# Cross-attention value products in parts of 2, 2 and 3 query tiles instead of 4 and 3

**Profile.** The page is one execution under the profiler, slowest core; times in us unless marked ns, Lnnn a source line. Parts: engine busy times, 40 slices in busy tenths (PEclk is TensorE's granted clock), DMA queues, the critical chain, the costliest instruction groups (busy, mean ns, idle before and its releaser), DMA issues. The chain is left out here.

```text
span 1586.6 us, 30516 instructions
## 1 busy us (share of the span) xinstructions
PE 1556.5 (98%) x9077; PEld 1397.7 (88%) x9077; DVE 1195.8 (75%) x2408; ACT 993.8 (63%) x2363; POOL 986.7 (62%) x992
## 2 busy tenths in 40 slices
PE   8999999999999999999999999999999999789999
PEld 6889898989998999989898989898989989679998
DVE  5786868677777777677767686868777787589999
ACT  4666666666665666665666666666666666455555
POOL 4675766666666666665756575766666574465555
PEclk9999999999999999999999999999999999889999
DMA  5110011111111111011111100011111110432321
GB/s 147 40 46 33 34 37 39 39 39 39 39 39 39 39 39 39 19 39 39 39 39 39 38 32 32 34 38 39 39 39 39 39 40 1 117 75 69 69 59 57
DMA packets 29457, 71.05 MB, mean 45 GB/s; under 512 B 3056, under 2 KB 21200, under 8 KB 29424
## 3 DMA queue, kind: packets, MB, share of 16 engines
q1 hardware_dynamic: 29424, 70.64, 14.2%
HBM read 69.65 MB, written 0.97 MB: 45 GB/s over the span
## 5 line engine op out<-in xcount | busy, mean ns | idle before, releaser
L339 POOL TENSOR_SCALAR probs<-probs,small 128x500 f32<-128x500 f32 x672 | 448.0, 683 | 456.6 <-DVE small L620 444.3
L530 ACT ACTIVATE probs<-S,small 128x500 f32<-128x500 f32 x672 | 450.0, 674 | 424.9 <-DVE small L633 424.9
L608 DVE TENSOR_TENSOR pT_lo<-turned,pT_hi 125x512 fp32r<-125x512 f32 x672 | 441.5, 685 | 222.6 <-ACT pT_hi L544 222.5
L631 DVE TENSOR_REDUCE small<-S 128x1 f32<-128x500 f32 x672 | 449.8, 678 | 100.3 <-PE S L359 100.2
L544 ACT ACTIVATE pT_hi<-turned 125x512 fp32r<-125x512 f32 x672 | 376.7, 601 | 44.9 <-PE turned L395 42.6
L395 PEld LDWEIGHTS turned<-ident,probs 128*125 128x125 f32 x2688 | 327.4, 187 | 13.1 <-issue 1.4
L395 PE MATMUL turned<-ident,probs 128*125 128x128 f32 x2688 | 331.5, 272 | 1.2 <-DVE pT_lo L608 1.2
L378 PE MATMUL Ups<-pT_hi,ctx_hi 125*128 125x512 f32 (+1 forms) x768 | 282.2, 367 | 0.9 <-issue 0.8
L357 PE MATMUL S<-ctxT_hi,A_hi 128*128 128x500 f32 x672 | 279.5, 416 | 1.7 <-POOL A_lo L274 1.7
L380 PE MATMUL Ups<-pT_hi,ctx_lo 125*128 125x512 f32 (+1 forms) x768 | 279.6, 364 | 0.0
L379 PE MATMUL Ups<-pT_lo,ctx_hi 125*128 125x512 f32 (+1 forms) x768 | 279.4, 364 | 0.0
(11 more groups left out here) (152 smaller groups left out, 1683.2 us busy)
## 6 DMA issues: line engine op xcount, KB each, us to landing
raw<-ctxT SPq DMA_DIRECT2D x32, 750.0 KB
raw<-ctx SPq DMA_DIRECT2D x32, 750.0 KB
weight<-expert_weights SPq DMA_DIRECT2D x31, 224.0 KB, 3.3
gu_raw<-guT SPq DMA_DIRECT2D x8, 384.0 KB, 3.7
weight<-expert_weights SPq DMA_DIRECT2D x12, 168.0 KB, 3.2
weight<-expert_weights SPq DMA_DIRECT2D x16, 112.0 KB, 2.8
d_raw<-dT SPq DMA_DIRECT2D x8, 192.0 KB, 3.5
x1T<-xT SPq DMA_DIRECT2D x1, 896.0 KB, 8.1
```

Source lines behind the costliest of these rows:

```text
L339: nc.gpsimd.tensor_scalar(pr[:, c], pr[:, c], rec_sum[:, n % 2:n % 2 + 1], 1.0, ALU.mult, ALU.mult).then_inc(norm_done, 1)
L530: nc.scalar.activation(probs[n % 2][:, t * THIRD:t * THIRD + THIRD], S[:, t, 0:THIRD], ACT.Exp, bias=neg_max[:, n % 2:n % 2 + 1], accum_ou ...
L608: nc.vector.tensor_tensor(pT_lo[half][:, c, r], turned[q][0:KP, :, :], pT_hi[half][:, c, r].bitcast(F32), ALU.subtract).then_inc(lo_done, 1)
L631: nc.vector.tensor_reduce(part_max[:, t:t + 1], S[:, t, 0:THIRD], AX.X, ALU.max).then_inc(pmax_done, 1)
```

**Timings so far.**

| what | value |
|---|---|
| runs | 1591.83 us median of 3 (1589.93 to 1592.98) |
| span of the profiled execution (its time outside the profile isn't recorded) | 1586.6 us |
| PE busy | 1556.5 us (98%) |
| PE weight loads (PEld) | 1397.7 us (88%) |
| DVE busy | 1195.8 us (75%) |
| ACT busy | 993.8 us (63%) |
| POOL busy | 986.7 us (62%) |
| PE busy from 300 to 1200 us, in the attention | 899.9 of 900 us, clock granted in full (1.00) |
| the three groups of value products (lines 378 to 380) | 282.2, 279.4 and 279.6 us |
| data moved | 71.05 MB, mean 45 GB/s |

**Task.**

```python
x = x + xattn(layernorm(x), ctx)      # x: 32 x 56 x 128, ctx: 32 x 1500 x 128
y = ffn(layernorm(x))                 # top 2 of 8 experts and a shared one
return x + y
# xattn: 16 heads of 64
q, k, v = x @ Wq.T, ctx @ Wk.T, ctx @ Wv.T
attn = softmax(q @ k.T * 64 ** -0.5)
out = (attn @ v) @ Wo.T + bo
```

**Modification.** The seven tiles of a batch go into parts of 2, 2 and 3 tiles. The transposed probabilities of all parts rotate through two buffers of three tiles, in place of one of four and one of three. The value products of the parts are laid into other steps. The context is split in steps 0 and 1 of a batch, the transposed context of the next batch in steps 2 and 3, the projected queries in step 4; the loads of `raw` change places accordingly. The projections move from steps 3 to 6 of a pair to steps 6 to 9, the output product from step 7 to step 4. `PV_AT` maps a step of a batch to the part and the chunks of the context (12 of 125 rows) that its value products take; steps 0, 1 and 2 finish the batch before.

```diff
-HALF_TILES = (4, 3)
+PART_TILES = (2, 2, 3)
...
+PT_COLS = max(PART_TILES) * 128
...
-PV_AT = {5: (0, range(0, 3)), 6: (0, range(3, 6)), 0: (0, range(6, 9)), 1: (0, range(9, 12)),
-         2: (1, range(0, 4)), 3: (1, range(4, 8)), 4: (1, range(8, 12))}
+PV_AT = {3: (0, range(0, 6)), 4: (0, range(6, 12)), 5: (1, range(0, 4)), 6: (1, range(4, 8)), 0: (1, range(8, 12)),
+         1: (2, range(0, 6)), 2: (2, range(6, 12))}
...
             sp.wait_ge(raw_free, 1)
+            load(0)
+            sp.wait_ge(raw_free, 2)
             load_T(1)
-            sp.wait_ge(raw_free, 2)
-            load(0)
             with sp.Fori(1, B - 1) as b:
                 sp.wait_ge(raw_free, 2 * b + 1)
+                sp.dma_start(raw[0:KP, :], ctx[bass.ds(b, 1)].rearrange("a (p c) d -> (a p) (c d)", c=KC)).then_inc(raw_loaded, 16)
+                sp.wait_ge(raw_free, 2 * b + 2)
                 sp.dma_start(raw[:, 0:M], ctxT[bass.ds(b + 1, 1)].rearrange("a d m -> (a d) m")).then_inc(raw_loaded, 16)
-                sp.wait_ge(raw_free, 2 * b + 2)
-                sp.dma_start(raw[0:KP, :], ctx[bass.ds(b, 1)].rearrange("a (p c) d -> (a p) (c d)", c=KC)).then_inc(raw_loaded, 16)
...
+                if i == 0:
+                    pool.wait_ge(raw_loaded, 16 * (2 * b + 2))
+                    held(pv_done, PARTS * (b - 1))
                     round_hi(ctx_hi[u][:], raw[0:KP, :].rearrange("p (c d) -> p c d", c=KC))
-                if i == 4:
-                    pool.wait_ge(pool_hi, his + 3)
+                if i == 1:
+                    pool.wait_ge(pool_hi, 3 * b + 2)
                     rest_lo(ctx_lo[u][:], raw[0:KP, :].rearrange("p (c d) -> p c d", c=KC), ctx_hi[u][:]).then_inc(ctx_split, 1)
                     pool.wait_ge(ctx_split, b + 1)
                     pool.sem_inc(raw_free, 1)
+                if not last_batch:
+                    if i == 2:
+                        split_T_hi(b + 1, nu, 2 * b + 3)
+                    if i == 3:
+                        split_T_lo(nu, 3 * b + 3)
+                        pool.wait_ge(ctxT_split, b + 2)
+                        pool.sem_inc(raw_free, 1)
+                    if i == 4:
+                        split_A(k + u, nu, 3 * b + 4)
...
-                half, chunks = PV_AT[i]
-                m = n if i >= 5 else n - TILES
+                part, chunks = PV_AT[i]
+                m = n if i >= 3 else n - TILES
...
-                last_tile = TILES * b + (3 if half == 0 else 6)
+                last_tile = TILES * b + PART_AT[part] + PART_TILES[part] - 1
+                f = PARTS * u + part
+                buf = f % 2
...
-                        need(pe, U_copied[1 - half], b if half == 0 else b + 1)
+                        need(pe, U_copied, PARTS * b + part)
                     if c % CQ == 0 or c == chunks[0]:
                         pe.wait_ge(lo_done, 3 * last_tile + c // CQ + 1)
-                    out = Ups[:, 0:HALF_TILES[half] * P]
-                    nc.tensor.matmul(out, ctx_hi[u][:, c, :], pT_hi[half][:, c, :], start=(c == 0), stop=False)
-                    nc.tensor.matmul(out, ctx_hi[u][:, c, :], pT_lo[half][:, c, :], start=False, stop=False)
-                    mm = nc.tensor.matmul(out, ctx_lo[u][:, c, :], pT_hi[half][:, c, :], start=False, stop=(c == KC - 1))
+                    w = PART_TILES[part] * P
+                    out = Ups[:, 0:w]
+                    nc.tensor.matmul(out, ctx_hi[u][:, c, :], pT_hi[buf][:, c, 0:w], start=(c == 0), stop=False)
+                    nc.tensor.matmul(out, ctx_hi[u][:, c, :], pT_lo[buf][:, c, 0:w], start=False, stop=False)
+                    mm = nc.tensor.matmul(out, ctx_lo[u][:, c, :], pT_hi[buf][:, c, 0:w], start=False, stop=(c == KC - 1))
...
-                if 3 <= n <= 6 and not no_next(k):
-                    if first(k) and n == 3:
-                        pe.wait_ge(x_copied, TT // 4 + 1)
-                    project(k + 1, n - 3)
-                if n == 7 and not first(k):
+                if 6 <= n <= 9 and not no_next(k):
+                    project(k + 1, n - 6)
+                if n == 4 and not first(k):
                     output(k - 1)
 
-            turns(pe, step, 8)
+            turns(pe, step, 5)
```

More of the change, by code:

```diff
@@ L39 @@
 THIRD = M // 3
-HALF_TILES = (4, 3)
+PART_TILES = (2, 2, 3)
+PARTS = len(PART_TILES)
+PART_AT = [sum(PART_TILES[:g]) for g in range(PARTS)]
+PART_OF = [g for g, n in enumerate(PART_TILES) for _ in range(n)]
+PT_COLS = max(PART_TILES) * 128
 PAIRS = B // 2
@@ L155, in attention @@
         bo_col = small[:, 14:15]
-        half_a_bytes = 2 * KC * HALF_TILES[0] * P * 4
+        pT_bytes = 2 * 2 * KC * PT_COLS * 4
         with ExitStack() as start:
@@ L168, in attention @@
             used = 4 * (2 * HEADS * P + 2 * TT * D + TT * (6 + 2 + 1 + 1) + 1)
-            sb(start, "pad", [P, (half_a_bytes - used) // 4])
+            sb(start, "pad", [P, max(0, pT_bytes // 2 - used) // 4])
             wv_sb, wo_sb = (sb(start, n, [DH, HEADS, P]) for n in ("wv_sb", "wo_sb"))
-        pT_hi, pT_lo = zip(*([sb(st, f"pT_{part}{h}", [KP, KC, HALF_TILES[h] * P], F32R) for part in ("hi", "lo")]
+        pT_hi, pT_lo = zip(*([sb(st, f"pT_{part}{h}", [KP, KC, PT_COLS], F32R) for part in ("hi", "lo")]
                              for h in range(2)))
@@ L184, in attention @@
         t_ready, hi_done, lo_done = sem("t_ready"), sem("hi_done"), sem("lo_done")
-        pv_done, U_copied = sem("pv_done"), [sem("UA_copied"), sem("UB_copied")]
+        pv_done, U_copied = sem("pv_done"), sem("U_copied")
         A_made, A_copied = sem("A_made"), sem("A_copied")
@@ L224, in tile_of, with part_of @@
             return exists, k * STEPS + m, m % TILES, k * 2 + m // TILES
-        def half_of(i):
-            return (0, i) if i < HALF_TILES[0] else (1, i - HALF_TILES[0])
+        def part_of(i):
+            return PART_OF[i], i - PART_AT[PART_OF[i]]
         @block.sync
@@ L371, in values @@
                         pe.wait_ge(ctx_split, b + 1)
-                        if first(k) and half == 0:
+                        if first(k) and part == 0:
                             pe.wait_ge(F_copied, HEADS // 4)
-                        need(pe, U_copied[1 - half], b if half == 0 else b + 1)
+                        need(pe, U_copied, PARTS * b + part)
                     if c % CQ == 0 or c == chunks[0]:
                         pe.wait_ge(lo_done, 3 * last_tile + c // CQ + 1)
-                    out = Ups[:, 0:HALF_TILES[half] * P]
-                    nc.tensor.matmul(out, ctx_hi[u][:, c, :], pT_hi[half][:, c, :], start=(c == 0), stop=False)
-                    nc.tensor.matmul(out, ctx_hi[u][:, c, :], pT_lo[half][:, c, :], start=False, stop=False)
-                    mm = nc.tensor.matmul(out, ctx_lo[u][:, c, :], pT_hi[half][:, c, :], start=False, stop=(c == KC - 1))
+                    w = PART_TILES[part] * P
[3 more added lines that the diff above has]
+                    mm = nc.tensor.matmul(out, ctx_lo[u][:, c, :], pT_hi[buf][:, c, 0:w], start=False, stop=(c == KC - 1))
                 if chunks[-1] == KC - 1:
@@ L404, in project @@
                     pe.wait_ge(A_copied, AEV * k + j)
+                else:
+                    need(pe, y_copied, k - 1)
                 bank = start_banks[j] if first(k) else misc
@@ L413, in output @@
             def output(k):
-                pe.wait_ge(A_copied, AEV * (min(k + 2, PAIRS - 1) if isinstance(k, int) else k + 2) + AEV)
-                pe.wait_ge(U_copied[0], 2 * k + 2)
-                pe.wait_ge(U_copied[1], 2 * k + 2)
+                pe.wait_ge(A_copied, AEV * (min(k + 1, PAIRS - 1) if isinstance(k, int) else k + 1) + AEV)
+                pe.wait_ge(U_copied, PARTS * (2 * k + 2))
                 for h in range(HEADS):
@@ L453, in step @@
                             mm.then_inc(x_turned, 1)
[L454 to L459, removed]
+                if first(k) and n == 0:
+                    pe.wait_ge(loaded_vo, 32)
+                    products(0, Ups, wv_sb, wo_sb, F_made)
+                if first(k) and n == 1:
+                    pe.wait_ge(F_copied, 1)
+                    products(1, Ups, wv_sb, wo_sb, F_made)
+                    pe.wait_ge(x_copied, TT // 4 + 1)
+                    products(2, misc, wv_sb, wo_sb, F_made)
+                if first(k) and n == 2:
+                    pe.wait_ge(F_copied, 2)
+                    products(3, Ups, wv_sb, wo_sb, F_made)
                 values(k, n)
                 turn(k, n)
-                if 3 <= n <= 6 and not no_next(k):
-                    if first(k) and n == 3:
-                        pe.wait_ge(x_copied, TT // 4 + 1)
-                    project(k + 1, n - 3)
-                if n == 7 and not first(k):
+                if 6 <= n <= 9 and not no_next(k):
+                    project(k + 1, n - 6)
+                if n == 4 and not first(k):
                     output(k - 1)
-            turns(pe, step, 8)
+            turns(pe, step, 5)
         @block.scalar
```

(47 more changed lines are left out.)

**Effect.**

| kernel | runs | profiled execution | its span |
|---|---|---|---|
| before | 1590.88 us median (1589.31 to 1592.98) | | 1586.6 us |
| after | 1626.25 us median (1624.80 to 1628.23) | 1628.23 us | 1626.3 us |

The account below looks back on a forecast made before the run. PE was taken to set the pace in the attention, running matmuls without a gap. From 1591.8 us, 12 for a new wait at chunk 4 less 2 back at the ends gave 1602 us, between 1592 and 1612.

Parts of the forecast that it names:

- The work stays: PE in the attention: its matmul work was to cost the same, 256 columns taken at 0.1155 us, with weight loads still hidden.
- 36 matmuls a part then cost what they did: Value products: a part's matmuls of 256 columns, at 0.1155 us each, were to take as long as before.
- The wait at chunk 4: Value products in step 3: PE waits for DVE's quad 1 of part 0's last tile; 0.38 us a batch, 12 us in all.
- Two microseconds back at the ends: First batch and tail: values start two steps sooner and fewer are left for the tail, saving 2 us.
- The late load of ctxT as the upper end: Context's transposed half, loaded one step ahead of its split: just fits; a transfer like the other load's 8 us costs over 1 us a batch.
- The other side: Strongest way to a faster result: DVE's quad 1 comes before PE reaches chunk 4, no wait, 1588.5 us; faster had chance 0.08.

**Why the prediction was wrong.**

The forecast was 1602 us, from 1592 to 1612, slower with a chance of 0.79; measured are 1626.25 us. The direction holds, the size doesn't.

- **The work stays: held for the matmuls, failed for the steps.** The step that failed is that the prediction counted one new wait of PE, at chunk 4, and put nothing for a wait at the transposes. It took 256 columns at 0.1155 us; they come 0.1135 to 0.118 us apart, so the same products cost nearly the same. With all matmuls of the change kept and only laid evenly over the steps the kernel took 1594.12 us, 4.2 more than the kernel before. But "36 matmuls a part then cost what they did" looked at a part and not at a step. Before, 9 matmuls of 512 and 12 of 384 columns made every step 2.08 us of value products. The change makes it 2.08 us in two steps of a batch, 3.12 in two and 1.38 in three. This was to be seen in the diff with the prices that the prediction had worked out, and it wasn't looked for.
- **The short steps are the main cause, 25.6 of the 38.9 us that 16 pairs make in the profile.** In the steps with 1.38 us PE comes to the transposes 3.5 us into the step instead of 4.2. They write three PSUM banks, four transposes (a quad) each. The second and third quad may not overwrite their banks before VectorE has made the lo parts (what rounding leaves over) from them, which it ends at 3.78 and 4.38 us, because it puts two of its three lo parts behind the maxima; PE's weight loads for these quads are now due at about 3.8 and 4.3 us. Nothing in the long steps gives the loss back, since PE sets their length (6.47 us: 2.12 of scores, 3.12 of value products, 1.23 of transposes). The transposes and what follows them take 25.96 us a pair instead of 24.36: 1.31 us a pair is the wait of the transposes, and 0.29 comes at the turn of the loop. Moving chunks alone so that three steps of a batch have 1.39 us, in the kernel before with its old parts, took it from 1589.97 to 1611.26 us.
- **The wait at chunk 4: the right mechanism.** In step 3 PE takes the fifth of the twelve context chunks, chunk 4, ahead of the lo part that it needs: without a wait it would be there 3.5 us into the step in one batch of a pair and 3.7 in the other, and VectorE ends that part at 3.78, as the prediction had it. The wait was put at 0.38 us a batch, 12 us; the trace has 0.46 us in the first case and 0.25 in the second, 11 us over 16 pairs. In the first case about 0.17 us lie behind VectorE's end, where the prediction had put 0.10; that two unequal waits come near the price of one is partly luck. Put back alone into the evenly laid kernel, at 0.24 us a batch, it added 9.0 us.
- **Two microseconds back at the ends, as value products start sooner where PE has room and fewer are left for the tail: held, as far as the profiles show.** Value products now begin in step 3 of the first pair and not in step 5, and steps 1 to 4 together take 21.9 us there, as against 22.0 before. From the first score of the last step to the start of the last matmul of the output product are 20.09 us instead of 23.03, 2.9 less, of which 0.5 come from the last step being a short one. The profile of the changed kernel also has the first score 1.4 us later and a first step of 6.29 us instead of 4.79, which is half of the 3.1 us by which its first pair is longer (80.80 against 77.68). Neither is shown to belong to the change: the evenly laid kernel, with the same code there, had its first score 0.4 us earlier than the kernel before, and the kernel before with only chunks moved had a first step of 6.41 us.
- **The late load of ctxT as the upper end: it came late and cost nothing that the runs show.** GpSimd waited for it 21 times in 900 us, 29.0 us in all. In the evenly laid kernel it waited longer, 43.2 us, and the time was within 4.2 us of before. GpSimd had room for it.
- **The other side**, no wait at chunk 4 and 1588.5 us, didn't come: the wait was there. Its sum was off too, as 1591.8 less 2 to 3 us is 1588.8 to 1589.8.

The Trainium skill, Perfetto Trace Analysis, section Identifying the Most-Contended Engine, says that the busy share of matmuls is not a good measure of how near a kernel is to its limit, and names the share of the peak matmul rate (MFU) and the busy share of weight loads instead. The traces agree on the first: PE is busy for 98% of both spans. The weight loads' share rose from 88% to 90% in the slower kernel, which has 1152 more of them, so here it doesn't rank these two; between the changed kernel and the evenly laid one, which have equally many, it is 90% and 91%, higher in the faster one.

**What to carry to other kernels.**

When work of the pacing engine is re-cut, add it up for each step of the schedule and not over the loop: a step cut below the length of another engine's chain is bounded by that chain, and the steps that grow by as much don't give it back. For each step, set the time at which the pacing engine reaches every semaphore against the time at which it is signalled. With pipelined matmuls read the loss from start to start, by the length of a repeated group such as twelve transposes, because busy shares and the list of waits hardly show it.

**What the runs showed of the hardware.**

- A short wait of PE costs more than its length: after the wait at chunk 4 the next matmul followed at 0.22 us and not at 0.11; of the 0.46 us lost, 0.11 are this. Behind the wait at the third quad, the second transpose followed at 0.18 us and not at 0.11. That it is the weight load, which no longer hides, is likely and was not tested.
- Matmuls of 256 columns ran 0.1135 us apart in some steps and 0.118 in others, at a granted clock of 1.00 (2.4 GHz) in both; what decides it stays open. Those of 512 columns stay at 0.23 us. The Trainium skill, TensorE: Matmul & The Clock Gate, section Back-to-back issue gap, lists 262 cycles for 256 columns as the gap of an isolated matmul, which at 2.4 GHz is an estimate of 0.109 us; the traces, of a stream with a weight load for each matmul, are 4 to 8% above it.
- The last step of the loop took as long where the loop goes back as behind its last turn in the kernel before (5.43 us) and in the evenly laid one (5.50), where PE ran without waits. Where the transposes of that step had waited, it took 0.29 us longer in the changed kernel (5.26 against 4.97) and 0.27 in the kernel before with chunks moved (5.23 against 4.96).
